# A two-layer kernel on eight cores: a later load of half of W1, a later second load of x, and input mixing woven into the squares

## The diff under test

Three edits. In POOL's program, the quarters 2 and 3 of W1 are issued behind a wait for `a_tr[0]`, the transposes of the first block of the attention output; before, all went out in one run. The four `x_again` move from k = 19, 20, 21, 22 to k = 22, 26, 30, 34. In DVE's mix stage, the 16 mixed inputs of the next block are made two behind each square, where they stood behind the eighth.

```diff
--- before.py
+++ after.py
@@ -1091,8 +1091,8 @@
                 for i in range(8):
                     e.wait_ge(ac.at("mix", "k", qc * 8 + i))
                     h.tensor_tensor(k_act(i), k_act(i), k_act(i), op=ALU.mult).then_inc(*dv.inc("mix", "sq", qc * 8 + i))
-                if qc + 1 < QC:
-                    mixes(qc + 1, 0, 16)
+                    if qc + 1 < QC:
+                        mixes(qc + 1, i * 2, i * 2 + 2)
 
                 def finish(tt):
                     if tt >= 4:
@@ -1222,10 +1222,12 @@
                     e.wait_ge(mm.at("kv", "all"))
                     w1_quarter(0, 4, 8)
                     row("mlp", "b2_row")
-                    for c in range(1, 4):
-                        w1_quarter(c, 0, 8)
-                if 19 <= k < 23:
-                    x_again(k - 19)
+                    w1_quarter(1, 0, 8)
+                    e.wait_ge(a_tr[0].at("all"))
+                    w1_quarter(2, 0, 8)
+                    w1_quarter(3, 0, 8)
+                if k in (22, 26, 30, 34):
+                    x_again((k - 22) // 4)
 
                 if k in (8, 9):
                     weight_tile_in(k + 1)
```

## The program it belongs to

```
x = ln(x + L0_attn(x)); x = ln(x + L0_ffn(x)); x = ln(x + L1_attn(x)); x = ln(x + L1_ffn(x))

L0_attn: Q,K,V = ln(x Wq + bq), ln(x Wk + bk), ln(x Wv + bv)
         phi_Q, phi_K = tanh(Q Wfq + bfq) + 1, tanh(K Wfk + bfk) + 1
         KV, Ksum = sums over keys of phi_K * score (x) V, phi_K * score
         a = ln(phi_Q KV / (phi_Q Ksum + 1e-6));  h = a + gelu(a W1 + b1) W2 + b2;  return h + x
L0_ffn:  gate/up/down products on inputs and weights rounded to blockwise fp4 (16 values a scale)
L1_attn: causal softmax attention, 16 heads of 64
L1_ffn:  xr = mu_r x + (1 - mu_r) x_prev;  xk = mu_k x + (1 - mu_k) x_prev
         out = sigmoid(xr W_r) * (relu(xk W_k)^2 W_v)
```

## Where the time went without the edit

| | us |
|---|---|
| median of two runs | 2311.55 (2298.94 and 2324.17) |
| the profiled execution | 2303.85 |
| its span on the slowest core (core 0) | 2302.3 |
| spans of the eight cores | 2272.5 to 2302.3 |
| mean granted TensorE clock of the cores | 0.944 to 0.961 |
| busy on core 0: PE, DVE, ACT, POOL | 2025.1, 1338.6, 782.3, 405.7 |

### One profiled run, no edit

How to read it: one execution, slowest core, us unless ns; L and a number is a source line. 1 busy time by engine, 2 the same in 40 slices (tenths; PEclk the granted TensorE clock), 3 DMA queues, 4 the chain that set the end, 5 groups by cost and what they waited for, 6 DMA issues and landing times.

```text
span 2302.3 us, 29777 instructions; the slowest of 8 cores (2272.5 to 2302.3 us)
## 1 busy us (share of the span) xinstructions
PE 2025.1 (88%) x10108; PEld 855.1 (37%) x10108; DVE 1338.6 (58%) x2249; ACT 782.3 (34%) x1107; POOL 405.7 (18%) x553
## 2 busy tenths in 40 slices
PE   5999897798999997699999999699988988898877
PEld 2333343343444442234444444344322222233333
DVE  2668665355646464278788888534334343455665
ACT  1563433551415151102121122100048988523222
POOL 5222243033423233000000000100023233300000
PEclk9999999899999998878899999899999999998899
DMA  9993579378362629771211122580020000281001
GB/s 150 147 184 82 106 151 184 78 147 238 108 217 91 222 78 224 150 128 39 44 35 39 37 44 44 89 170 1 1 37 1 1 1 1 43 155 23 37 37 74
DMA packets 283252, 209.33 MB, mean 91 GB/s; under 512 B 224608, under 2 KB 228960, under 8 KB 282592
## 3 DMA queue, kind: packets, MB, share of 16 engines
q1 hardware_dynamic: 241632, 104.63, 22.0%
q0 software_dynamic: 41472, 102.80, 21.1%
HBM read 174.36 MB, written 38.27 MB: 92 GB/s over the span
## 4 chain that ended last, share of the span: by engine, by line
PE 51%; DVE 18%; ACT 9%; issue 7%; SPq 6%; DMA 5%; POOL 2%; DVEq 1%; ACTq 0%; POOLq 0%
PE ps L287 39%; ACT BIG L686 7%; PE ps L407 7%; SPq L1290 3%; DVE BST L773 3%; SPq L1265 2%; DVE BIG L1079 2%; DMA BIG<-w2scr 2%; PE ps L291 1%; PE ps L498 1%; DVE QSC L968 1%; DVE QG L960 1%; DMA BIG<-BIG 1%; DMA ROT<-w_gate 1%; PE ps L481 1%
## 5 line engine op out<-in xcount | busy, mean ns | idle before, releaser
L287 PE MATMUL ps<-BIG 128*128 128x512 f16 x5568 | 1264.5, 388 | 160.5 <-DVE ROT L1107 31.6
L287 PEld LDWEIGHTS ps<-BIG 128*128 128x128 f16 x5568 | 545.7, 100 | 857.0 <-issue 310.0
L407 PE MATMUL ps<-BIG 128*128 128x512 f16 x1024 | 238.0, 393 | 39.4 <-DMA BIG<-w2scr 33.6
L686 ACT ACTIVATE BIG<-ps 128x1024 f16<-128x1024 f32 (+1 forms) x320 | 259.3, 935 | 36.5 <-PE ps L481 36.4
L1056 DVE RECIPROCAL XST<-ps 128x512 f32<-128x512 f32 x32 | 107.4, 3358 | 170.3 <-PE ps L501 169.6
L287 PE MATMUL ps<-BIG,KVN 128*128 128x512 f16 (+1 forms) x768 | 168.1, 382 | 20.2 <-DVE bct L1018 19.0
L407 PEld LDWEIGHTS ps<-BIG 128*128 128x128 f16 x1024 | 101.3, 101 | 174.3 <-issue 67.3
L498 PE MATMUL ps<-BIG 128*64 128x512 f16 (+3 forms) x640 | 120.3, 370 | 21.2 <-POOL BIG L1249 20.0
L649 ACT ACTIVATE BIG<-ps,consts_f_s 128x512 f16<-128x512 f32 x128 | 87.0, 685 | 144.7 <-PE ps L287 144.1
L773 DVE BATCH_NORM_STATS2 BST<-ps 128x6 f32<-128x512 f32 x128 | 82.9, 690 | 84.1 <-PE ps L291 80.2
L481 PE MATMUL ps<-BIG 64*128 64x512 f16 (+3 forms) x640 | 115.4, 351 | 13.5 <-ACT BIG L686 11.2
(11 more groups left out here) (185 smaller groups left out, 1964.7 us busy)
## 6 DMA issues: line engine op xcount, KB each, us to landing
BIG<-w2scr SPq DMA_DIRECT2D x128, 256.0 KB, 4.5
wgoA<-bct POOLq DMA_DIRECT2D x33, 256.0 KB, 4.3
w2scr<-W POOLq DMA_DIRECT2D x32, 256.0 KB, 6.3
BIG<-W POOLq DMA_DIRECT2D x32, 256.0 KB, 31.4
y<-BIG SPq DMA_DIRECT2D x16, 512.0 KB, 2.6
XST<-w_gate POOLq DMA_DIRECT2D x12, 512.0 KB, 7.9
BIG<-xT POOLq DMA_DIRECT2D x32, 128.0 KB, 22.4
ROT<-w_gate POOLq DMA_DIRECT2D x8, 512.0 KB, 11.1
```

What stands on the lines that cost most here:

```text
L287: last = h.matmul(bank, lhs[j], rhs[j][b], start=(j == 0), stop=(j == n - 1 and extra is None))
L407: last = h.matmul(DB[j][half], blk(G3, k2, 512, j * 128, j * 128 + 128), blk(WAB, k2 % 8, 1024, half * 512, half * 512 + 512), start=(k2 = ...
L686: h.activation(prob(n)[:, :, q0:512], PSW[n % 2][:, :].rearrange("p (h c) -> p h c", c=512)[:, :, q0:512], AF.Exp).then_inc(*ac.inc("attn" ...
```

## A guess before measuring

The prediction took PE, busy 2025 of 2302 us, as the bound, so only its gaps could be won. Gains of 12.3 + 5.4 + 36.5 = 54.2 us from 2303.85 gave 2250 us, range 2230 to 2275.

## Measured

Run time went down by 2.7%.

The changed kernel takes 2254.09 us, the median of 11 executions (2240.92 to 2500.64), the kernel before 2319.32 us over 10 (2298.94 to 2530.99). The ratio is 0.9733, with a 95% interval of 0.9682 to 0.9783: 2.7% faster. The far upper ends are disturbed executions, in which the cores of one die or of both show a lower granted clock: the medians given here count them, every ratio leaves them out. The profiled execution of the changed kernel took 2252.16 us with a span of 2250.6 us on its slowest core, 5; that of before took 2303.85 us, so the profiled pair lies 51.7 us apart where 54.2 were forecast.

What follows compares the result with a forecast made beforehand.

Steps and rivals of the forecast that it cites:

- W1, block 0's landing: At the first gap, block 0's transposes would land at 389.0 in place of 414.2, 25.2 us earlier.
- W1, block 1's collision: Block 1's transposes would run into W1's second half: new gap 12.0 us, plus 3.0 for slow matmuls behind it.
- The term of the sum, 12.3 us: Net gain of the W1 edit: a shift of 27.3 us less 15.0 us lost at block 1.
- What stands behind the new wait on POOL: Tile loads, stores and W1's later quarters queued behind POOL's wait would come in time; cost none.
- x in the first W2 stretch: With two groups of x loads moved out, PE would gain 5.4 us in the first W2 stretch.
- x among the W1 chains: Four x transfers ahead of store 31 take 6.8 us; the delay was taken as hidden, at worst PE loses 6.8.
- Mixing: In the mix stage, mixing between squares would gain 12.5 us in block 0 and 12.0 in each of two more, 36.5 us.
- the gap is near nothing: In the mix stage, PE's wait before the next block would nearly vanish, though DVE would still set the pace.
- Block 1 slipping through: Rival: block 1's transposes get through before W1's second half fills the queues; 2235 us, chance 0.12.
- The load edits giving nothing: Rival: the W1 and x edits gain nothing and only mixing counts, 36.5 us; 2267 us, chance 0.20.
- Late squares: Rival: in the mix stage a 3.3 us step makes eighth squares 3 to 4 us late; 2258 us, chance 0.05.
- The clock did not fall: Rival in every stage: denser PE work lowers its granted clock; 2349 us at 0.90, chance 0.03.

Runs made afterwards that it cites:

- the repetition: The unmodified changed kernel run again, on one chip in the same rounds as a version with three more edits: 2237.63 us, ratio 0.9737.
- x at the stages' ends: The changed kernel with the second load of x behind tiles 22, 28, 41 and 54 instead of 22, 26, 30 and 34: 2247.66 us.
- The later square root: The changed kernel with ACT's fourth square root of a mix block moved behind the next block's second relu: 2237.73 us.
- holding W1 back further: The changed kernel with W1's quarters 2 and 3 behind the transposes of block 1 instead of block 0: 2246.69 us, ratio 0.9738.
- the mixing in later squares: The changed kernel with four mixed inputs behind each of squares 4 to 7 in place of two behind each of eight: 2264.64 us.
- a quarter behind each block: The changed kernel with W1's quarter 2 behind block 0's transposes and quarter 3 behind block 1's: 2233.08 us, ratio 0.969.

## Looking back

### Why the prediction was right or wrong, point by point

The forecast was 2250 us in a range of 2230 to 2275, and the median is 2254.09, in the repetition 2237.63. Its case came out, three gaps shortened and a new wait at block 1, but several steps inside it missed, and they partly cancel, so that the closeness of the total is in part luck.

**W1, block 0's landing: right.** 9.3 us and 0.7 were taken, 7.9 measured; the wait of 26.6 us went.

**W1, block 1's collision: right in kind, its gap mis-sized.** The step "New gap 12.0 us, and 3.0 for the slow matmuls behind it" came out as 6.65 us on the slowest core and 4.3 to 9.1 on all. Two terms made it. Block 1 took 30.4 us from scaling to landing and not 34.2, though DVE's scaling had become slow in it (below; that is not what makes it late, as on core 6, where the scaling took 1.97 us, block 1 still took 29.5 us); and ACT asked for block 1 at 432.67 - 8.43 = 424.24, 29.0 us behind block 0's gain and not 26, so the 2.1 us of recovery that I had subtracted there did not show. Together: landing 37.5 us behind block 0's in place of 40, request 29.0 in place of 26, a wait of 8.4 in place of 14 at ACT. The slow matmuls behind it were there: eight in 3.57 us at a granted clock of 0.50, the 1.2 GHz level, where eight before the gap took 1.89. The sign "one of 10 to 13 us at gelu n = 5" missed with it. Of the other signs, three transposes of block 1 took 1.72, 9.59 and 11.80 us of SP, only the last of them "near 12"; and block 1's landing kept within its bounds of 415 and 435, since core 5 stands 8.3 us behind the core of the forecast (its scaling of block 0 starts at 387.33, there at 379.03), so that its 432.67 is 424.4 on that clock. The term of the sum, 12.3 us, measured 14.4 in the changed kernel, 17.6 in its repetition, and 17.4 for this edit alone.

**What stands behind the new wait on POOL: right for PE.** POOL waited 41.48 us, and no wait of PE from 375 to 490 us names W1's last quarters or a weight tile.

**x in the first W2 stretch: right, slightly low.** 5.4 us taken, 6.1 measured, and the loads at 7.2 us in the median, a little over the "below 7" that I had asked for.

**x among the W1 chains: missed.** "I take the delay as hidden" did not hold. The second W1 run is longer by 1.3 us in the changed kernel and by 2.6 with the x edit alone. Of this, 0.8 us is one wait for a gelu: it is 2.2 us long (the row at 591.23) in all eight profiles with x at k = 30 in which I read it, and 1.4 in the six without (the kernel before, the mixing edit alone, the W1 edit alone, and the three with x at the stages' ends). Those six take 62.9 to 63.7 us for the run. The rest of the difference is of the size of what one core differs from the next, 62.8 to 64.7 us in the kernel before, and stays open.

**Mixing: right in size, one term missed.** 36.5 us taken and 36.9 measured; a step 2.8 us and 2.78 measured; blocks 43.3 and 43.6 us apart for "43 to 44". But "the gap is near nothing" did not hold: 1.3 to 1.8 us are left ahead of each block. The forecast's distance between blocks, 55.6 - 12.0 = 43.6 us, lay 2.0 us above PE's own 41.6 for 192 matmuls, so the term had room for such a wait though the words had none. The 0.5 us allowed for a late eighth square stood for a wait that does not occur: PE's three waits in this stage, 4.7 us together, all name ACT's relu. The later square root showed that ACT and DVE both hold the pace.

**Sum.** By stages 56.1 us and 59.2 in the repetition, by the profiled pair 51.7, by the ratio 62 (0.0267 of 2319, to within 12), in the forecast 54.2. W1 and x gave 2 to 5 and 0.7 us more than their terms, the second W1 run took 1.3 back.

**The rivals.** Block 1 slipping through was refuted by its 30.4 us and by the wait it left; holding W1 back further showed what it would have been worth. The load edits giving nothing was refuted by both edits alone, W1 with 0.9945 [0.9897, 0.9993] and an entry shorter by 17.4 us, x by its 6.1 us in W2's first block. Late squares did not occur at 2.78 us a step and did at 5.01. The clock did not fall: with PE denser it was granted 0.953 to 0.973 in the mean, and 1.00, the 2.4 GHz level, over the 60 us of the window above.

### What to carry to other kernels

Where a short chain of small transfers stands on the critical path, count what the other queues hold at that moment, and place a bulk load in lots no longer than the time between two such chains: holding all of it back behind the first chain moves the collision to the second, while one lot behind each left no wait longer than the 1.8 us that stood there before. Where an engine does a block of work that others do not need yet while they wait for it, spread that work over its idle moments, and check that the step it lengthens stays below the time from one of its inputs to the next. The step and the rate gave the value of the edit here, 36.5 us for 36.9; the same working missed the mixing in later squares, 184.3 us where it gave 174 to 178, because it left out the slow matmuls. So count each gap of PE with the slow matmuls behind it.

### What the runs showed of the hardware that I had not expected

**VectorE is held up by GpSimd's arithmetic, not by its issuing of transfers.** In the DVE rows above, the four scaling instructions of block 0 take 1.92 us and those of block 1 4.58. The first three of the latter run at 0.48 us each; the fourth ends at 406.89, after 3.13 us, while POOL's multiplication runs from 404.55 to 406.60. On core 6 of the same execution the scaling of block 1 falls beside POOL's transfers instead. The timelines of DVE and of POOL there:

```profile
392.22 1.97 DVE L926 TENSOR_SCALAR BIG<-BIG,BST 128x1024 f16<-128x1024 f16 x4
```

```profile
385.86 8.62 POOL L1169 DMA_DIRECT2D BIG<-W  x16 [37.07 <-DMA BIG<-BIG]
394.98 1.98 POOL L1147 TENSOR_TENSOR bct<-bct,QG 128x1024 f16<-128x1024 f16 x1
```

POOL issues transfers all through it and the four take 1.97 us. With a quarter behind each block POOL multiplies later, and they take 1.91 us. On the seven cores of the changed kernel's profile where the two meet, the held instruction ends 0.29 to 0.30 us behind POOL's, whether POOL's takes 2.04 us or 2.34. The Trainium skill, "SBUF — State Buffer", section "SBUF: two separate sides", says that VectorE, in its two-port modes among others, and GpSimd take a shared pair of ports as an exclusive lock: whichever starts first has it for its whole instruction, and the other is blocked until then. The trace agrees in that DVE's instruction ended 0.29 us behind POOL's. It differs in the order: by its record DVE's had started 0.79 us before POOL's, longer than the 0.48 us of its neighbours, and was the one that waited. Why it was not through by then is open, and no row shows in which mode the scaling runs.

**A short gap costs a third to two thirds as much again in slow matmuls**: three waits of 4.31 us brought 2.45, 2.94 and 1.43 us in the 96 matmuls behind each, in the kernel with the mixing in later squares.
